# A graph network's edge sort: columns made four at a time, and 184 of them by TensorE instead of 161

### Which function is being tuned?

```python
x + _L0_gnn_ref(_layernorm(x), L0_gnn_W, edge_weight, src, dst)
# h = x @ W.T
# msgs = edge_vals[:, None] * h[edge_col]
# out = segment_sum(msgs, edge_row, num_segments=3125)
```

### What does the change do?

The columns of SortColumns are made in groups of four, in a ring of two groups instead of a ring of six columns. The position's one-hots of a group come from one tensor_tensor comparison, and VectorE's two scaled planes from one multiplication each of these one-hots by the values; before, each was a tensor_scalar per column. The chunk's one-hots, ScalarE's activations and the matmuls stay one per column; the semaphores count groups. GpSimd's Scatter takes 9 x 23 = 207 columns instead of 230, and TensorE 184 instead of 161. LateScatter comes in thirds instead of halves, the third behind two more loads. The helper `over(ap, width)` repeats each element width times and `along(ap, n)` repeats the row n times.

```diff
--- before.py
+++ after.py
@@ -49,7 +49,7 @@
 SPILL = CHUNKS + 1
 SCATTER_STEP = 23
 SCATTER_PARTS = (12, 11)
-BY_DMA = 10 * SCATTER_STEP
+BY_DMA = 9 * SCATTER_STEP
 BY_PE = PER_ROW - BY_DMA
 BLOCK = 32
 BLOCKS = 15
@@ -543,25 +543,34 @@
             n[0] += size
             return room[:, n[0] - size:n[0]]
 
-        self.planes = 5
+        self.planes, self.each = 5, 4
         self.of_rest = range(2, 5)
+        self.batches = BY_PE // self.each
+        assert BY_PE % self.each == 0
         self.bits = [part(BY_PE).bitcast(I32) for _ in range(3)]
         self.values = [part(BY_PE) for _ in range(self.planes)]
-        self.ring = 6
-        self.of_low = [part(P // 2).bitcast(F16) for _ in range(self.ring)]
-        self.of_chunk = [part(CHUNKS // 2).bitcast(F16) for _ in range(self.ring)]
-        self.scaled = [[part(P // 2).bitcast(F16) for _ in range(self.planes)] for _ in range(self.ring)]
+        self.low16 = part(BY_PE // 2).bitcast(F16)
         self.iota16 = part(CHUNKS // 2).bitcast(F16)
+        after = n[0]
+        self.ring = 2
+
+        def columns(width):
+            return part(self.each * width // 2).bitcast(F16).rearrange("p (q d) -> p q d", d=width)
+
+        self.of_low = [columns(P) for _ in range(self.ring)]
+        self.of_chunk = [columns(CHUNKS) for _ in range(self.ring)]
+        self.scaled = [[columns(P) for _ in range(self.planes)] for _ in range(self.ring)]
+        assert n[0] <= room.shape[1]
+        n[0] = after
         self.filled = part(CHUNKS)
         self.pieces = [part(CHUNKS).bitcast(I32) for _ in range(3)]
-        assert n[0] <= room.shape[1]
         self.middle = float(NODES // 2)
         self.ready = c.counter("sort_onehots_ready")
-        self.r0 = self.ready.reserve(2 * BY_PE)
+        self.r0 = self.ready.reserve(2 * self.batches)
         self.scaled_ready = c.counter("sort_values_ready")
-        self.v0 = self.scaled_ready.reserve(BY_PE)
+        self.v0 = self.scaled_ready.reserve(self.batches)
         self.used = c.counter("sort_columns_used")
-        self.u0 = self.used.reserve(BY_PE)
+        self.u0 = self.used.reserve(self.batches)
         self.saved = c.nc.dram_tensor("records_by_pe", [P, BY_PE * 5], F32, kind="Internal").ap()
         self.s0 = c.store.reserve(32)
 
@@ -577,6 +586,7 @@
         rec = plan.rec.rearrange("p (j r) -> p j r", r=4)[:, BY_DMA:PER_ROW, :]
         weight = rec[:, :, 2].bitcast(I32)
         v.mark(dve.tensor_copy(self.iota16, c.iota[:, 0:CHUNKS]))
+        v.mark(dve.tensor_copy(self.low16, plan.position[:, BY_DMA:PER_ROW]))
         v.mark(dve.tensor_scalar(self.values[0], rec[:, :, 0].bitcast(I32), -self.middle, None, ALU.add))
         v.mark(dve.tensor_scalar(self.values[1], rec[:, :, 1], 1.0, None, ALU.add))
         v.mark(dve.tensor_scalar(self.bits[0], weight, 2047, None, ALU.bitwise_and))
@@ -589,19 +599,23 @@
         for k in range(3):
             v.mark(dve.tensor_copy(self.values[2 + k], self.bits[k]))
         v.wait(dve)
-        for j in range(BY_PE):
-            k, at = j % self.ring, BY_DMA + j
-            if j >= self.ring:
-
-                dve.wait_ge(self.used.sem, self.u0 + j - self.ring + 1)
-            low, chunk = plan.position[:, at:at + 1], plan.high[:, at:at + 1]
-            dve.tensor_scalar(self.of_low[k], self.iota16[:, 0:P], low, None, ALU.is_equal).then_inc(self.ready.sem, 1)
-            dve.tensor_scalar(self.of_chunk[k], self.iota16, chunk, None, ALU.is_equal)
-            for n in range(2):
-                ins = dve.tensor_scalar(self.scaled[k][n], self.iota16[:, 0:P], low, self.values[n][:, j:j + 1],
-                                        ALU.is_equal, ALU.mult)
+        n = self.each
+        for g in range(self.batches):
+            k, at = g % self.ring, g * n
+            if g >= self.ring:
+
+                dve.wait_ge(self.used.sem, self.u0 + g - self.ring + 1)
+            dve.tensor_tensor(self.of_low[k], along(self.iota16[:, 0:P], n), over(self.low16[:, at:at + n], P),
+                              ALU.is_equal).then_inc(self.ready.sem, 1)
+            for q in range(n):
+                dve.tensor_scalar(self.of_chunk[k][:, q, :], self.iota16,
+                                  plan.high[:, BY_DMA + at + q:BY_DMA + at + q + 1], None, ALU.is_equal)
+            dve.wait_ge(self.ready.sem, self.r0 + 2 * g + 1)
+            for m in range(2):
+                ins = dve.tensor_tensor(self.scaled[k][m], self.of_low[k], over(self.values[m][:, at:at + n], P),
+                                        ALU.mult)
             ins.then_inc(self.ready.sem, 1)
-        dve.wait_ge(self.used.sem, self.u0 + BY_PE)
+        dve.wait_ge(self.used.sem, self.u0 + self.batches)
         sums = [c.bank[3 + n][:, 0:CHUNKS] for n in range(self.planes)]
         v.mark(dve.tensor_copy(plan.node, sums[1]))
         v.mark(dve.tensor_scalar(self.filled, sums[1], 1.0, self.middle, ALU.min, ALU.mult))
@@ -618,23 +632,27 @@
         v.wait(dve)
 
     def scalar(self, act):
-        for j in range(BY_PE):
-            k = j % self.ring
-            act.wait_ge(self.ready.sem, self.r0 + 2 * j + 1)
-            for n in self.of_rest:
-                ins = act.activation(self.scaled[k][n], self.of_low[k], ACT.Copy, scale=self.values[n][:, j:j + 1])
+        for g in range(self.batches):
+            k = g % self.ring
+            act.wait_ge(self.ready.sem, self.r0 + 2 * g + 1)
+            for q in range(self.each):
+                j = g * self.each + q
+                for m in self.of_rest:
+                    ins = act.activation(self.scaled[k][m][:, q, :], self.of_low[k][:, q, :], ACT.Copy,
+                                         scale=self.values[m][:, j:j + 1])
             ins.then_inc(self.scaled_ready.sem, 1)
 
     def tensor(self, pe):
         c = self.c
-        for j in range(BY_PE):
-            k = j % self.ring
-            pe.wait_ge(self.ready.sem, self.r0 + 2 * j + 2)
-            for n in range(self.planes):
-                if n == self.of_rest[0]:
-                    pe.wait_ge(self.scaled_ready.sem, self.v0 + j + 1)
-                ins = pe.matmul(c.bank[3 + n][:, 0:CHUNKS], self.scaled[k][n], self.of_chunk[k],
-                                start=j == 0, stop=j == BY_PE - 1)
+        for g in range(self.batches):
+            k = g % self.ring
+            pe.wait_ge(self.ready.sem, self.r0 + 2 * g + 2)
+            for m in range(self.planes):
+                if m == self.of_rest[0]:
+                    pe.wait_ge(self.scaled_ready.sem, self.v0 + g + 1)
+                for q in range(self.each):
+                    ins = pe.matmul(c.bank[3 + m][:, 0:CHUNKS], self.scaled[k][m][:, q, :], self.of_chunk[k][:, q, :],
+                                    start=g == 0 and q == 0, stop=g == self.batches - 1 and q == self.each - 1)
             ins.then_inc(self.used.sem, 1)
 
 
@@ -2990,11 +3008,13 @@
     room = c.w_area[:, 0:2048]
     parts = c.big_a_r[:, :]
     aggregated = tiles_of(c.big_b, D, TILES * D)
-    late = do(LateScatter(c, by_src, sort, 0, BY_PE // 2))
+    thirds = [k * BY_PE // 3 for k in range(4)]
+    late = do(LateScatter(c, by_src, sort, *thirds[0:2]))
     do(Aggregate(c, tiles_of(c.big_b), parts, room, aggregated, own=False))
-    late = do(LateScatter(c, by_src, sort, BY_PE // 2, BY_PE), late)
+    late = do(LateScatter(c, by_src, sort, *thirds[1:3]), late)
     ffn1 = load_ffn(512, "L1_ffn_Wr", ["L1_ffn_br"], "L1_ffn_b1", "L1_ffn_b2")
     gain1 = do(Load(c, [everywhere("L1_ffn_gamma", 1792, D), everywhere("L1_ffn_beta", 2048, D)]))
+    late = do(LateScatter(c, by_src, sort, *thirds[2:4]), late)
     do(BatchNorm(c, aggregated, c.vec[:, 0:D], c.vec[:, D:2 * D], c.big_a), affine1)
     do(RowStats(c, c.x))
     ffn(ffn1, 512, ACT.Gelu, "pooled", c.x, None, "L1_ffn_W1", "L1_ffn_W2", False, onto=False)
```

### What does the profiler show before the change?

One profiled execution on the slowest core, in us unless ns is written; L12 is line 12 of the kernel. 1 busy time (PEld: TensorE's weight loads), 2 busy tenths in 40 slices (PEclk: granted clock), 3 DMA queues, 4 the chain that ended last, 5 costly groups with the idle time before them and its releaser, 6 DMA issues.

```text
span 4178.9 us, 54551 instructions
## 1 busy us (share of the span) xinstructions
PE 2935.6 (70%) x14829; PEld 2121.5 (51%) x14829; DVE 2154.9 (52%) x5297; ACT 1024.7 (25%) x2778; POOL 1384.5 (33%) x1407
## 2 busy tenths in 40 slices
PE   0294488888843977937939899999889319917174
PEld 0152244544432965726927444576668319806163
DVE  7999377777751333066774332344464622234333
ACT  0291223333221322034410233200040103302021
POOL 0477477777604223482001000000101742220422
PEclk9996699999956988967969999999999559957597
DMA  0330244444613654700047100477528226640156
GB/s 15 37 43 3 85 157 162 156 163 152 136 55 132 205 196 152 254 7 22 18 143 239 34 0 0 144 238 224 166 103 274 52 79 200 205 133 24 63 178 198
DMA packets 288364, 505.77 MB, mean 121 GB/s; under 512 B 64398, under 2 KB 161846, under 8 KB 288150
## 3 DMA queue, kind: packets, MB, share of 16 engines
q1 hardware_dynamic: 236454, 399.20, 30.9%
q0 software_dynamic: 51696, 103.76, 8.6%
HBM read 401.44 MB, written 101.37 MB: 120 GB/s over the span
## 4 chain that ended last, share of the span: by engine, by line
PE 64%; DVE 14%; DMA 7%; issue 5%; POOL 4%; ACT 2%; SPq 1%; POOLq 1%; DVEq 1%; ACTq 1%
PE psum L1017 18%; PE psum L1317 11%; PE psum L836 7%; PE psum L845 6%; PE psum L2462 5%; PE psum L2473 4%; DMA arena<-rows_by_slot 4%; PE psum L636 4%; PE psum L2130 3%; POOL rows_by_slot L2349 3%; PE psum L1307 2%; DVE arena L517 1%; DVE big_b L422 1%; PE psum L1105 1%; POOLq L216 1%
## 5 line engine op out<-in xcount | busy, mean ns | idle before, releaser
L1017 PE MATMUL psum<-big_a_rounded,arena_rounded 128*128 128x512 f32 (+1 forms) x3125 | 765.3, 401 | 94.8 <-DMA arena_rounded<-adjacency 94.8
L1017 PEld LDWEIGHTS psum<-big_a_rounded,arena_rounded 128*128 128x128 f32 (+1 forms) x3125 | 576.7, 188 | 243.2 <-issue 99.8
L795 POOL DMA_INDIRECT big_b<-table,edge_row x440 | 452.4, 1028 | 183.5 <-PE psum L845 98.9
L1317 PE MATMUL psum<-w_area,arena 128*128 128x256 f32 (+2 forms) x1400 | 430.3, 444 | 18.9 <-ACT arena L1383 8.6
L836 PE MATMUL psum<-big_b 128*128 128x512 f16 x1320 | 371.6, 392 | 32.3 <-DVE big_b L812 31.2
L810 DVE TENSOR_SCALAR big_b<-big_b,last_in_chunk 128x1600 f16<-128x1600 f16 x440 | 301.1, 684 | 158.4 <-PE psum L845 125.5
L1317 PEld LDWEIGHTS psum<-w_area,arena 128*128 128x128 f32 x1400 | 286.2, 237 | 137.8 <-issue 98.4
L1055 POOL TENSOR_TENSOR big_b<-big_b,w_area 128x256 f32<-128x256 f32 (+1 forms) x75 | 56.8, 793 | 870.9 <-ACT w_area L1046 870.9
L2548 POOL DMA_INDIRECT outputs_by_token<-arena,edge_row x168 | 161.6, 962 | 476.2 <-DVE arena L2541 475.9
L845 PE MATMUL psum<-big_b 128*128 128x256 f32 x880 | 313.7, 440 | 0.0
L2462 PE MATMUL psum<-arena,big_b 128*128 128x128 f32 x2240 | 285.3, 280 | 0.0
(11 more groups left out here) (410 smaller groups left out, 4437.3 us busy)
## 6 DMA issues: line engine op xcount, KB each, us to landing
arena_rounded<-adjacency SPq DMA_DIRECT2D x250, 384.0 KB, 3.8
big_b<-in_L_ffn_W_dram SPq DMA_DIRECT2D x112, 512.0 KB, 3.8
arena_rounded<-adjacency SPq DMA_DIRECT2D x125, 448.0 KB, 4.3
arena_rounded<-adjacency SPq DMA_DIRECT2D x125, 352.0 KB, 3.5
arena<-rows_by_slot SPq DMA_DIRECT2D x168, 129.0 KB, 3.6
adjacency<-big_b SPq DMA_DIRECT2D x25, 800.0 KB
adjacency<-big_b SPq DMA_DIRECT2D x25, 768.0 KB, 3.7
big_a<-outputs_by_token SPq DMA_DIRECT2D x24, 640.0 KB, 9.0
```

Of the source, the lines that this page charges most:

```text
L795: pool.indirect_dma_start(self.rows[:, k % STEP, :], None, c.table, bass.IndirectOffsetOnAxis(ap=c.edge_row[:, k:k + 1], axis=0)).then_inc ...
L1017: ins = pe.matmul(out, left, self.parts[:, s, :], start=s == 0, stop=last, skip_group_check=True)
L1317: ins = pe.matmul(bank[:, 0:hi - lo], self.columns[:, u % 2, b * P:(b + 1) * P], self.w[:, b, lo:hi], start=b == 0, stop=b == self.blocks - 1)
```

### What were the times without the change?

| what | value |
|---|---|
| median of three runs | 4171.16 us (4170.1 to 4172.76) |
| profiled execution, time / span | 4180.67 us / 4178.9 us |
| mean granted clock of TensorE | 0.853 of full |
| PE busy | 2935.6 us (70%) |
| DVE busy | 2154.9 us (52%) |
| ACT busy | 1024.7 us (25%) |
| POOL busy | 1384.5 us (33%) |

### Faster or slower?

The edit cost 2.8% of the run time.

The changed kernel takes 4286.49 us (4283.84 to 4287.37), the kernel before 4170.63 us. The ratio is 1.0278 (95% interval 1.026 to 1.0295): 116 us slower. The forecast was 4190 us, 4179 to 4199. The profiled execution of the changed kernel took 4283.84 us, at a mean granted clock of 0.847, against 0.853 before.

A forecast was written before the change was run, and what follows sets the result against it. In the sort TensorE, VectorE and ScalarE were taken as full together, with TensorE still needing 0.926 us a column. The longer sort adds 20 us, scatter changes nothing: 4171 + 20 = 4191 us; predicted 4190 us, 4179 to 4199.

The forecast's parts named there:

- 0, perhaps 2 us of disturbance: Late scatter beside layer 1: growing from 161 to 184 columns, about 28 us in GpSimd's background, costs 0 to 2 us.
- 23 more columns cost TensorE about 20 us: Sort's matmuls: at 0.926 us a column, 184 columns take 170 us plus 2 to 3 to fill, against 151.4.
- the cheaper VectorE buys no time: Sort: VectorE needs about 3.0 us per four columns against TensorE's 3.7, so the pace stays about 0.926 us a column.
- nothing of the shorter scatter returns: GpSimd's scatter in the sort: ends some 32 us earlier, but the slots' load doesn't wait for it, so 0 us returns.
- The strongest way to the other side: Degree stage and projection, freed of scatter, return 13 us, steadier groups a few: 4174 us; faster 0.05, within 0.2% 0.12.

### Why was the prediction wrong?

**The main cause was missed.** Of the 116 us, about 90 are a wait that the change adds far from the sort. The late scatter (the indirect transfers that write TensorE's sorted records to DRAM beside layer 1) came in thirds, and the third part joins the second as a stage, which orders it behind it. In this kernel a join holds every engine at its next stage, here the batch norm. VectorE idled 86.98 us ahead of it, where it had idled 0.31. With SyncE alone waiting for the second part, and nothing else changed, the kernel took 4204.43 us, the ratio to the kernel before fell from 1.0278 to 1.0058 (92 us of 4170.63) and the idle time to 0.32 us. With only the late scatter of the old kernel cut in thirds and joined so, that kernel got 77.6 us of the same wait and took 4255.02 us, 1.0169 times as long.

**The step that failed** is the one that gave the late scatter "0, perhaps 2 us of disturbance", since GpSimd has no other work near and "nothing soon waits for it". It judged the transfers by the engine that makes them. It didn't follow the new join to what it does to engines that take no part. Before, there was one join, of the second half to the first. It cost nothing: the first half's last transfer started at 1730.77 us, 44 us ahead of the aggregation's last addition, and VectorE began the batch norm after 0.31 us of idle time. The new join is to a part whose load starts at 1793.58 us, when the aggregation has ended, so the whole part lies in the wait. The trace after adds up to the wait: 61 transfers 1.27 us apart (starts at 1796.31, 1797.58, 1798.85) are 77.5 us, and the load, the landing and the hand-over 9 to 10 more.

**That 23 more columns cost TensorE about 20 us was right.** The forecast was 0.926 us a column and 2 to 3 us to fill the first group. The run of matmuls grew from 151.39 to 173.94 us, 22.6 us, and the load of the slots started 23.2 us later. With 184 columns made one at a time, and no join of the third part, it started 20.0 us later, so some 3 us are the grouping's. The two kernels with 184 columns and without that join, grouped and single, measured ratios of 1.0058 and 1.0056, 23 to 24 us.

**That the cheaper VectorE buys no time was right.** In 70 us of the sort it fell from 70.00 to 55.98 us busy, 2.95 us a group of 3.7 (3.0 forecast, though a comparison or multiplication of 128x512 took 0.68 to 0.69 us where about 0.6 was forecast), while TensorE made 378 and 379 matmuls at a granted clock of 1.00, all 70 us busy. With single columns instead of groups, at 184 columns, the time was 4204.25 against 4204.43 us. The grouping alone, at the old split, measured 5 us slower (0 to 10), which is hardly clear of noise; in the trace it put the load of the slots back by 2.3 us. It saved nothing.

**That nothing of the shorter scatter returns was right, but its size was wrong.** It was to end 32 us earlier with 23 transfers fewer. Its last transfer started at 463.3 us instead of 468.7, only 5.4 us earlier. With the same 207 transfers beside single columns it started at 439.5, 29 us earlier. So the grouping slows GpSimd, and took 24 of those us. No time hangs on it at this split, as the load of the slots starts at 521.63. Nor did the 29 us return: with them the stretch from the end of the matmuls to that load took 160.4 us, against 160.9 before.

**The strongest way to the other side** (the degree stage and projection getting faster without the scatter beside them) didn't come about: from the end of the sort's matmuls to the load of the slots it takes 160.9 us in both (521.63 - 360.77, and 498.42 - 337.54 before). That alone is a weak test, as the scatter ended only 5.4 us earlier. With single columns it ended 29 us earlier, ahead of the projection, and the stretch took 160.4 us: at most 0.5 us came back. The scatter ran beside the degree stage in every kernel here, so what that stage would gain without it isn't shown.

**What stays open:** in the two profiled executions the delay of 23.2 us at the slots' load has shrunk to 16.1 at the aggregation of layer 1. From that load to the aggregation it takes 1131.2 us before and 1131.1 with the late scatter alone in thirds, 1127.6 with groups at the old split, and 1123.6 to 1125.4 in the three kernels with 184 columns. So it seems to go with the kernel, though each has one trace, and single executions of the kernel before lie between 4167 and 4189 us. No run shows the cause. The two profiled executions differ by 103 us, of which the traces show these 16 and the wait; the medians differ by 116, and the profiled execution of the kernel before, at 4180.67 us, lies 10 above its median.

### What carries over to other kernels?

Cutting a background task into one more piece adds an ordering point. Before it is costed at nothing, follow the wait it needs to every engine that the scheduling code makes hold it, and give it to the one engine that needs it. Where TensorE did its matmuls back to back (70.00 of 70 us), cheaper operand making on VectorE saved nothing, and moving work to TensorE cost its full price; where the relieved engine's finish wasn't waited for, nothing came back.

### What did the runs show of the hardware?

Fewer and wider instructions of VectorE slowed GpSimd's indirect transfers, though VectorE was busy for less time. From 250 to 320 us GpSimd issued 52 transfers beside single-column tensor_scalar instructions and 44 beside groups with 128x512 tensor_tensor instructions (52.48 and 54.62 us busy, with 8 copies in either), and 207 of them spanned 295 us in the first case and 319 in the second. GpSimd's timeline in the changed kernel, start and us:

```profile
262.28 1.45 POOL L723 DMA_INDIRECT edge_slots<-arena  x1 [0.30 <-issue]
264.04 0.97 POOL L723 DMA_INDIRECT edge_slots<-arena  x1 [0.31 <-issue]
265.31 0.97 POOL L723 DMA_INDIRECT edge_slots<-arena  x1 [0.30 <-issue]
266.58 1.32 POOL L723 DMA_INDIRECT edge_slots<-arena  x1 [0.30 <-issue]
268.21 1.21 POOL L723 DMA_INDIRECT edge_slots<-arena  x1 [0.30 <-issue]
```

The two transfers that start while VectorE multiplies (two instructions from 262.21 to 263.49 us, two more from 265.78 to 267.06) take 1.45 and 1.32 us. The one that starts during a comparison of 128x512 (267.88 to 268.57 us) takes 1.21. The two that start outside all of these take 0.97, though a comparison or a multiplication begins during them. The same holds for the 91 transfers that start between 190 and 335 us: the 34 that start outside the two-tensor instructions take 0.96 to 1.02 us, the 38 that start during a multiplication 1.21 to 1.95, and the 19 that start during a comparison 0.98 to 1.45. Beside single columns, in the kernel before, 107 transfers of the same stretch take 0.96 to 1.11. In the degree stage, whose comparisons also read two tensors, transfers take 1.1 us. The Trainium skill, "GPSIMD Engine Reference", section 1, Specifications, says that GpSimd's SBUF interfaces are shared with VectorE, with contention when VectorE's instruction has two SBUF inputs or runs in a two-port mode; the trace agrees, with 1.45 against 0.97 us. That it is the two inputs, and not the instruction's length, is seen in the batch norm, beside the late scatter. From the changed kernel's timeline:

```profile
1894.52 6.83 DVE L1720 TENSOR_TENSOR big_a<-big_b,arena 128x6400 f32<-128x6400 f32 x1
1895.62 6.57 POOL L684 DMA_INDIRECT edge_slots<-edge_node  x1 [0.30 <-issue]
...
1922.06 1.75 DVE L1726 RECIPROCAL arena<-arena 128x256 f32<-128x256 f32 x1 [0.48 <-ACT arena L1759]
1922.87 0.97 POOL L684 DMA_INDIRECT edge_slots<-edge_node  x1 [0.30 <-issue]
```

The transfer that starts during a subtraction of two tensors takes 6.57 us and ends 0.84 us after it; all six such transfers of this batch norm take 6.55 to 6.57 us and end 0.83 to 0.85 us after VectorE's instruction. The one that starts during a reciprocal, which has one input and is longer (1.75 us) than a comparison of the sort (0.69), takes 0.97.
